# VectorE's order in a causal attention, and fetches, small operations and a choice moved in a second attention

**Trace summary.** How to read it: one execution, slowest core, us unless ns; L and a number is a source line. 1 busy time by engine, 2 the same in 40 slices (tenths; PEclk the granted TensorE clock), 3 DMA queues, 4 the chain that set the end, 5 groups by cost and what they waited for, 6 DMA issues and landing times.

```text
span 1265.5 us, 28863 instructions
## 1 busy us (share of the span) xinstructions
PE 1007.0 (80%) x9560; PEld 784.8 (62%) x9560; DVE 746.0 (59%) x2060; ACT 701.1 (55%) x2110; POOL 757.6 (60%) x1122
## 2 busy tenths in 40 slices
PE   2798988888889872999995668888888734999991
PEld 0455555554545541999994356666666633999991
DVE  1477776777777842444443276678987832444444
ACT  1377866766767651555562445666656532555550
POOL 6754555656565236565564467679998653655561
PEclk9999998989999995999997678889988966999996
DMA  7999970000000002677675999950000014667667
GB/s 261 389 389 389 329 257 12 11 10 12 11 16 13 8 18 80 177 195 196 197 204 176 384 390 390 404 114 14 12 17 19 18 32 118 191 200 200 189 179 199
DMA packets 121849, 203.15 MB, mean 161 GB/s; under 512 B 13280, under 2 KB 67224, under 8 KB 121574
## 3 DMA queue, kind: packets, MB, share of 16 engines
q1 hardware_dynamic: 107750, 182.25, 44.2%
q0 software_dynamic: 9728, 16.95, 3.9%
q10 hardware_dynamic: 4224, 2.10, 0.6%
HBM read 76.72 MB, written 127.65 MB: 161 GB/s over the span
## 4 chain that ended last, share of the span: by engine, by line
PE 34%; POOL 22%; issue 18%; DVE 12%; SPq 5%; ACT 4%; DMA 3%; POOLq 1%; another core or an unknown queue 0%; ACTq 0%; DVEq 0%
POOL rows_out L781 13%; PE bank L983 7%; PE bank L1326 4%; PE bank L1365 4%; PE bank L1286 3%; SPq L408 3%; POOL SETTLE L780 3%; DMA PT<-rows_out 2%; PE bank L1307 2%; PE bank L1281 2%; POOL rows_in L637 2%; SPq L718 2%; DVE NMP L1521 2%; PE bank L1344 2%; PE bank L520 1%
## 5 line engine op out<-in xcount | busy, mean ns | idle before, releaser
L806 ACT ACTIVATE QT<-bank,B 128x128 f32<-128x128 f32 x704 | 201.6, 369 | 183.8 <-PE bank L829 107.1
L1464 ACT ACTIVATE PT<-bank 128x512 f32<-128x512 f32 x320 | 187.7, 602 | 78.7 <-PE bank L1307 75.6
L781 POOL DMA_INDIRECT rows_out<-Y,XI x176 | 174.7, 993 | 89.8 <-POOL SETTLE L780 81.3
L829 PE MATMUL bank<-XIT,PT 128*128 128x128 f32 x1408 | 191.8, 280 | 1.8 <-issue 1.0
L840 PE MATMUL bank<-W,QT 128*128 x1408 | 187.2, 276 | 1.4 <-ACT QT L806 1.3
L829 PEld LDWEIGHTS bank<-XIT,PT 128*128 128x128 f32 x1408 | 173.9, 195 | 4.6 <-issue 2.2
L924 POOL TENSOR_TENSOR PT<-PT 128x512 f32<-128x512 f32 x128 | 157.2, 1261 | 31.6 <-ACT PT L1026 31.3
L840 PEld LDWEIGHTS bank<-W,QT 128*128 128x128 f32 x1408 | 171.9, 193 | 2.0 <-issue 2.0
L637 POOL DMA_INDIRECT rows_in<-XG,POS x128 | 126.8, 991 | 49.6 <-issue 36.0
L1326 PE MATMUL bank<-KT,QT 48*128 48x384 bf16 (+3 forms) x512 | 123.4, 312 | 7.3 <-DVE PX L1519 2.2
L1344 PE MATMUL bank<-QT,KT 50*128 50x384 bf16 (+3 forms) x512 | 124.0, 307 | 3.4 <-ACT PT L1464 2.6
(11 more groups left out here) (195 smaller groups left out, 2058.0 us busy)
## 6 DMA issues: line engine op xcount, KB each, us to landing
rows_in<-XI SPq DMA_DIRECT2D x32, 3120.0 KB, 28.7
PT<-in_w_dram SPq DMA_DIRECT2D x176, 256.0 KB
XI<-rows_in SPq DMA_DIRECT2D x176, 65.0 KB
W<-in_w2pack_dram SPq DMA_DIRECT2D x4, 1536.0 KB, 14.7
PT<-rows_out SPq DMA_DIRECT2D x24, 256.0 KB, 6.6
rows_in<-XI SPq DMA_DIRECT2D x2, 1560.0 KB
rows_out<-Y,XI POOLq DMA_INDIRECT x176
X<-in_h_dram SPq DMA_DIRECT2D x8, 256.0 KB, 5.0
```

Of the source, the lines that this page charges most:

```text
L781: pool.indirect_dma_start(out=rows_out, out_offset=bass.IndirectOffsetOnAxis(ap=XI_I[:, u, D + 1:D + 2], axis=0), in_=Y[:, u % 4, :], in_o ...
L806: a = act.activation(HT[:, u % 2, c, :], psH[u % 2][:, c * P:(c + 1) * P], ACT.Gelu, bias=B1[:, bass.ds(e * FC + c, 1)])
L829: mm = pe.matmul(psH[u % 2][:, c * P:(c + 1) * P], W1[:, u, c * P:(c + 1) * P], XIT[:, u % 2, :], start=True, stop=True)
L1464: act.activation(PT[:, m % PT_SLOTS, :], psB[m % 2][:, :], ACT.Exp, scale=float(D) ** -0.5).then_inc(exp_done, 1)
```

**Timings so far.**

| | us |
|---|---|
| three runs, median | 1279.46 (1275.76 to 1280.07) |
| the profiled execution, its time / its span | 1267.23 / 1265.5 |

**Reference program.**

```python
x = h                                                # 8 x 512 tokens, 128 wide
x = x + attn_a(layernorm(x))    # causal attention, 16 heads of 8, softmax over the tokens
x = x + ffn(layernorm(x))       # top 2 of 24 experts (128 -> 512 -> 128, gelu), gates, + its input
x = x + attn_b(layernorm(x))    # per token: 16 x 16 scores between the heads, softmax, values
x = x + ffn(layernorm(x))       # the same experts again
```

**Change tried.** In the causal attention, VectorE does `weigh`, `q2T_copy` and `add_attention` ahead of the `maxes` of their step, not behind them. In the attention across heads, SyncE's queue stores the empty rows two groups later, behind the fetches of groups 3 to 6; the two small operations ahead of the power in each layer norm, and `keep_more`, go from GpSimd to VectorE; and the first two operations of the choice, which stood within the slot's work on its tile, go to the end of the slot, with the four that stood there. One of the statistics of a routed group goes one slot earlier.

```diff
+        def add_eps(dve, n, stats, var_done, done):
+            dve.wait_ge(var_done, n + 1)
+            dve.tensor_scalar(stats[:, :, 0], stats[:, :, 0], -1.0, None, ALU.mult)
+            dve.tensor_scalar(stats[:, :, 1], stats[:, :, 1], EPS, None, ALU.add).then_inc(done, 1)
+        def power(pool, n, stats, rsd, shift, eps_done, power_done, done):
+            pool.wait_ge(eps_done, n - GROUPS + 1)
+            pool.tensor_tensor(rsd, stats[:, :, 1], NHALF[:, :], ALU.pow).then_inc(power_done, 1)
+            pool.wait_ge(power_done, n - GROUPS + 1)
+            pool.tensor_tensor(shift, stats[:, :, 0], rsd, ALU.mult).then_inc(done, 1)
...
-        def keep_more(pool, n):
+        def keep_more(dve, n):
...
@@ experts_sp: SyncE's queue, behind the experts' last result
                 fetch(sp, ph, g, 0)
                 if ph == 0:
                     fetch(sp, ph, g, 1)
-                    if 1 <= g <= GROUPS // 2:
+                    if 3 <= g <= GROUPS // 2 + 2:
                         sp.wait_ge(f_refill, 2)
-                        empty_rows(sp, 1, g - 1)
+                        empty_rows(sp, 1, g - 3)
@@ attb_pool: GpSimd, attention across heads
-                        group_deviation(pool, GROUPS + g + 1, (g + 1) % 2)
+                    group_power(pool, GROUPS + g + 1, (g + 1) % 2)
+                if s % GT == 3 and routed(g - 1):
+                    route_power(pool, GROUPS + g - 1)
...
-                if s % GT == 3 and routed(g - 1):
-                    wait(pool, r_xadd, GROUPS + g - 1)
-                    route_deviation(pool, GROUPS + g - 1)
-                    keep_more(pool, GROUPS + g - 1)
@@ attb_dve: VectorE, attention across heads
-                if s % GT == 2 and routed(g - 2):
-                    route_top(dve, GROUPS + g - 2, 0)
...
-                if s % GT == 2 and routed(g - 2):
-                    route_top(dve, GROUPS + g - 2, 1)
...
                     dve.wait_ge(f_done, g + 3)
+                    dve.wait_ge(b_xs, max(GT * (g + 1), 0))
                     for i in range(6):
                         group_stats(dve, GROUPS + g + 2, GT * (g + 2), g % 2, i)
+                    add_eps(dve, GROUPS + g + 2, MEAN[:, g % 2 * GT:g % 2 * GT + GT, :], f_var, f_eps)
+                if s % GT == 1 and routed(g - 1):
+                    dve.wait_ge(b_x, GT * (g - 1) + 2)
+                    route_stats(dve, GROUPS + g - 1, GT * (g - 1), 0)
                 if s % GT == 2 and routed(g - 2):
-                    for i in range(2, 6):
+                    for i in range(6):
                         route_top(dve, GROUPS + g - 2, i)
                 if s % GT == 2 and routed(g - 1):
                     dve.wait_ge(b_x, GT * g)
-                    for i in range(6):
+                    for i in range(1, 6):
                         route_stats(dve, GROUPS + g - 1, GT * (g - 1), i)
+                    add_eps(dve, GROUPS + g - 1, MEG, r_var, r_eps)
+                if s % GT == 0 and routed(g - 2):
+                    keep_more(dve, GROUPS + g - 2)
@@ VectorE, causal attention
             def slot(n, u, k):
+                if k == 0 and unit(u - 3):
+                    weigh(u - 3)
+                if k == 2 and unit(u - 1):
+                    q2T_copy(u - 1)
+                if k == 4 and u % 4 == 2 and 0 <= (u - 6) // 4 < BATCH:
+                    add_attention((u - 6) // 4)
                 if unit(u):
                     maxes(n, u, k)
                 if k == 9 and unit(u):
                     m_parts(u)
-                if k == 2 and unit(u - 1):
-                    q2T_copy(u - 1)
-                if k == 4 and u % 4 == 2 and 0 <= (u - 6) // 4 < BATCH:
-                    add_attention((u - 6) // 4)
-                if k == 0 and unit(u - 3):
-                    weigh(u - 3)
```

More of the change, by code:

```diff
@@ L188, in hybrid_layer @@
         r_more = sem("r_more")
+        f_eps = sem("f_eps")
+        r_eps = sem("r_eps")
+        bf_pow = sem("bf_pow")
+        br_pow = sem("br_pow")
         r_xg = sem("r_xg")
@@ L463, in group_deviation, with group_power, route_power @@
             deviation(pool, n, MEAN[:, group, :], RSD[:, group], SHIFT[:, group], f_var, f_pow, f_rstd)
+        def add_eps(dve, n, stats, var_done, done):
[7 more added lines that the diff above has]
+            pool.tensor_tensor(shift, stats[:, :, 0], rsd, ALU.mult).then_inc(done, 1)
+        def group_power(pool, n, par):
+            group = slice(par * GT, (par + 1) * GT)
+            power(pool, n, MEAN[:, group, :], RSD[:, group], SHIFT[:, group], f_eps, bf_pow, f_rstd)
+        def route_power(pool, n):
+            wait(pool, r_xg, n)
+            wait(pool, r_xadd, n)
+            power(pool, n, MEG, RSG[:, :], SHG[:, :], r_eps, br_pow, r_rstd)
         def route_stats(dve, n, T0, i):
@@ L606, in route_rows @@
                 dve.tensor_copy(POS[:, par, :, :], POSF[:, :, :]).then_inc(r_pos, 1)
-        def keep_more(pool, n):
-            wait(pool, r_xadd, n)
-            pool.wait_ge(r_rstd, n + 1)
-            pool.tensor_scalar(RSG1[:, :], RSG[:, :], 1.0, None, ALU.add).then_inc(r_more, 1)
+        def keep_more(dve, n):
+            wait(dve, r_xadd, n)
+            dve.wait_ge(r_rstd, n + 1)
+            dve.tensor_scalar(RSG1[:, :], RSG[:, :], 1.0, None, ALU.add).then_inc(r_more, 1)
         def keep_scaled(act, n, T0):
@@ L929, in slot @@
                     products(T + 1, (s + 1) % RING)
-                if s % GT == 0:
-                    if 1 <= g + 1 < GROUPS:
-                        group_deviation(pool, GROUPS + g + 1, (g + 1) % 2)
[L933 to L936, removed]
+                if s % GT == 0 and 1 <= g + 1 < GROUPS:
+                    group_power(pool, GROUPS + g + 1, (g + 1) % 2)
+                if s % GT == 3 and routed(g - 1):
+                    route_power(pool, GROUPS + g - 1)
+                if s % GT == 0 and routed(g - 2):
+                    route_numbers(pool, GROUPS + g - 2, g % 2, GT * (g - 2))
+                if s % GT == 0 and 2 <= g + 2 < GROUPS:
+                    combine(pool, 0, g + 2, g % 2)
                 if s % GT == 1 and routed(g - 3):
                     route_settle(pool, GROUPS + g - 3)
-                if s % GT == 3 and routed(g - 1):
-                    wait(pool, r_xadd, GROUPS + g - 1)
-                    route_deviation(pool, GROUPS + g - 1)
-                    keep_more(pool, GROUPS + g - 1)
                 if s % GT > 0 and routed(g - 3):
@@ L945, in slot @@
                     route_send(pool, GROUPS + g - 3, (g - 3) % 2, rows)
-            group_deviation(pool, GROUPS, 0)
+            group_power(pool, GROUPS, 0)
             over_eights(slot)
@@ L1135, in attb_dve @@
                 group_stats(dve, GROUPS, 0, 0, i)
+            add_eps(dve, GROUPS, MEAN[:, 0:GT, :], f_var, f_eps)
             over_eights(slot)
```

**Forecast.** With no engine full throughout either attention, waits in program order were to set the pace: 16 + 12 + 6 = 34 us off 1279.5, or 1246 us, 8 times in 10 between 1230 and 1267.

**Outcome.** Change in run time: -4.4%.

| | before | after |
|---|---|---|
| ten runs, median, us | 1275.16 (1268.03 to 1284.32) | 1218.37 (1214.23 to 1229.65) |
| the profiled execution, time / span | 1267.23 / 1265.5 | 1217.48 / 1215.8 |

The ratio is 0.9562, 95% interval 0.9525 to 0.9599: some 56 us off, where 34 were forecast. The profiled execution of before is on the fast side of its runs and that of after close to its median, so the two traces differ by 49.7 us, somewhat less than the runs.

The account below looks back on a forecast made before the run.

Parts of the forecast that it names:

- the first and the last term: Fetch waits at the start of the attention across heads, 16 us; VectorE's order in the causal attention, 6 us.
- the one between: Steady groups of the attention across heads: 2 us a group over six groups, 12 us, with GpSimd bounding the gain.
- I count 16 of the 23.7 us: Start of the attention across heads: of GpSimd's 23.7 us in four waits for fetched results, 16 us would be gained.
- GpSimd, busy nine tenths there, then bounds the gain: Steady groups across heads: VectorE frees about 4 us a group, but GpSimd, giving up some 1.5 us, limits gain to 2.
- The maximum, now later, holds the scores two steps on, so most is given back: Causal attention: later maxima delay the scores, leaving a gain of 0.2 us for each of 32 units, 6 us.
- little from the weighing: Causal attention: moving the weighing ahead of the maxima gains little; no separate size was given.
- the range: Whole kernel's time: between 1230 and 1267 us, 8 times in 10.
- a cost of 160 ns for each: Attention across heads, VectorE: the new small operations were to cost some 0.8 us a group.

**Why the prediction held in direction and missed in size.**

The main cause of the measured outcome is the pair of the fetch order and the choice at the slot's end in the attention across heads. The kernel before with these two alone took 1237.98 us against 1274.46, ratio 0.9701, of the whole change's 0.9562. The causal order alone gave 0.9895; the product, 0.9599, is the upper end of the whole change's interval (0.9525 to 0.9599). The small operations moved from GpSimd gave 1.0020 alone (0.9991 to 1.0049), and what they add beside the rest these runs don't separate.

The forecast was a sum: 16 us for the fetches at the start of the attention across heads, 12 us for the groups behind, 6 us for the causal attention. The steps that failed are the first and the last term, which measured 23.3 and 11.6 us, and the mechanism of the one between, where GpSimd was to bound the gain.

**"I count 16 of the 23.7 us" for the fetches: too small.** From the reduction of tile 0 to that of tile 8 the traces went from 79.1 to 55.8 us, 23.3 us, and with the fetch order alone to the same 55.8. The four combines before, in which GpSimd adds a group's fetched results into X, began at 724.4, 758.5, 792.9 and 834.9 us, each right behind a wait for its fetch, and with the choice moved alone at 725.7, 759.3, 793.5 and 836.3: the fetches land in the rhythm of the empty rows ahead of them and pace the engines, whatever these do. The Trainium skill, page "DMA: Bandwidth & Descriptors", section "Queues, rings and completion order", says that each DMA engine consumes a ring's descriptors in their order. The landing times agree: the first three came some 34 us apart behind stores of 12.5 MB at 391 GB/s, the fourth 42 us later behind 14.0 MB.

The nearness of 23.3 to the 23.7 us of all four waits is chance. The waits were 14.12, 3.22, 2.00 and 4.37 us, and only the first two, 17.3 us, lie between tile 0 and tile 8. Some 6 us more, which the sum had at nothing, came off the tiles behind these two waits, where TensorE's clock had been low. From tile 3 to tile 4 and from tile 7 to tile 8, first the kernel before, then with the fetch order alone (length; busy us and number of instructions of TensorE, its weight loads, VectorE, ScalarE and GpSimd; TensorE's granted clock, DMA share, GB/s):

```profile
737.37:746.18 8.81, 8.44 (x45) 7.22 (x46) 5.88 (x8) 3.72 (x18) 4.92 (x4) 0.73 1.03 407
772.89:782.50 9.61, 9.24 (x36) 7.33 (x35) 5.86 (x9) 4.37 (x20) 6.42 (x9) 0.50 1.02 401
```

```profile
722.27:729.09 6.82, 6.40 (x45) 5.33 (x46) 5.88 (x8) 4.11 (x20) 4.92 (x4) 1.00 1.03 328
752.53:758.30 5.77, 5.35 (x37) 4.29 (x36) 5.74 (x9) 3.31 (x16) 5.09 (x5) 1.00 1.02 395
```

These two are 2.0 and 3.8 us shorter. The other two waits, 6.4 us, brought nothing by themselves: from tile 8 to tile 16 the kernel before took 78.3 us and the one with the fetch order alone 77.6, while VectorE's wait for the routing scores grew from 36.8 to 46.3 us. So a wait that goes was worth more than its length where TensorE ran slowly behind it, and nothing where the next wait took its place.

**The terms were added as if they were independent: they were not.** The choice moved alone gave 0.9960; the trace shows its gain lost in a wait for a fetch of 12.25 us, which was 4.37 us before. With the fetches ahead as well, tile 8 to tile 16 took 70.6 us in place of 78.3. The sum could count both only because both were in the change.

**"GpSimd, busy nine tenths there, then bounds the gain": not borne out, and the near size is luck.** The forecast had 2 us a group over six groups, 12 us; the traces have 13.1 us, but as 3.3 us in each of the four groups from tile 8 to tile 24, and 1.2 us behind. Relieving GpSimd alone gained nothing. With the fetch order and the choice alone, where GpSimd keeps all its small operations, the four groups took 36.8, 33.8, 34.6 and 38.9 us; with the whole change 37.5, 33.6, 34.8 and 34.9; before 40.9, 37.4, 38.1 and 37.5. Three of the four gained in full without the relief; whether the fourth needed it no run separates. The cost before was VectorE's stand in the middle of the slot, and what followed on TensorE. In the timeline of the kernel before:

```profile
922.08 0.27 DVE L545 TENSOR_TENSOR bank<-bank,GB 128x96 f32<-128x96 f32 x1 [3.10 <-PE bank L520]
...
923.11 2.28 DVE L1097 TENSOR_TENSOR QS<-bank,QK 128x2048 f32<-128x2048 f32 x1
...
925.44 3.78 PE L983 MATMUL bank<-QS,IDF 128*128 128x128 f32 x16 [3.47 <-DVE QS L1097]
```

VectorE waits 3.10 us for the scores, its products come late, TensorE stands for 3.47 us, and its sixteen matmuls then take 3.78 us where they take 2.05 in other slots. Stretches of the same time show why (columns as in the stretches above: the clock is the third number from the end):

```profile
919.00:922.00 3.00, 2.97 (x23) 2.41 (x21) 0.00 (x0) 2.20 (x6) 2.67 (x4) 1.00 0.13 44
922.00:925.00 3.00, 0.00 (x0) 0.00 (x0) 2.92 (x5) 2.31 (x12) 3.00 (x3) 0.66 0.00 0
925.00:928.00 3.00, 2.56 (x12) 2.56 (x13) 2.86 (x16) 1.46 (x8) 2.35 (x3) 0.50 0.07 22
928.00:931.00 3.00, 2.63 (x13) 1.99 (x13) 2.74 (x5) 0.49 (x2) 2.86 (x3) 0.70 0.14 44
```

TensorE stands idle, and the granted clock goes to 0.50, the lower of its two levels (1.2 of 2.4 GHz), so a wait of 3.1 us is followed by 1.7 us more of slow matmuls. Six groups of the kernel before have this pause of 3.47 us, and their sixteen matmuls behind it took 3.35 to 3.79 us. After the change the longest pause ahead of such matmuls in this group is 2.43 us, and the clock stays up there:

```profile
868.11 2.05 PE L1007 MATMUL bank<-PT,IDF 128*128 128x128 f32 x16 [2.43 <-DVE PT L1119]
```

```profile
862.60:865.00 2.40, 2.40 (x21) 2.02 (x19) 2.37 (x3) 1.89 (x6) 2.32 (x4) 1.00 0.05 10
865.00:868.00 3.00, 0.68 (x3) 0.28 (x2) 3.00 (x5) 3.00 (x16) 3.00 (x4) 1.00 0.00 0
868.00:871.00 3.00, 2.89 (x23) 2.67 (x24) 2.93 (x16) 1.72 (x10) 2.84 (x3) 1.00 0.00 0
```

From tile 12 to tile 24 the whole change ran at 1.00, the kernel before at 0.91 to 0.96. That the slow matmuls follow from the pause is read from the order in time; no run held the clock up by itself. The Trainium skill, page "TensorE: Matmul & The Clock Gate", section "HAM oscillation — how this bites in real kernels", describes this for a wait on a DMA: a wait that comes back with every tile can bring the clock down every time. The trace agrees, with 0.50 to 0.58 behind the pause in each of the six groups.

**"The maximum, now later, holds the scores two steps on, so most is given back": wrong.** With the copy of q2 alone ahead of its maximum, TensorE's waits ahead of the transposes fell from 21.8 to 9.3 us and those ahead of the scores rose only from 70.5 to 71.9; the stage was 7.8 us shorter, where 6 were forecast for the whole causal order. With the weighing and the adding moved too it was 11.1 us shorter. The 3.3 us between these two are no more than equal code differs by in this stage, so whether "little from the weighing" missed stays open. In the whole change the causal stage gave 11.6 us.

The balance: the forecast took 34 us off 1279.5. In the traces it was 49.7, with 7.3 us more at the start (23.3 against 16), 5.6 more in the causal attention, 1.1 more from tile 8 to 24, and 1.7 of scattered remains. The median of before in ten runs is 4.3 us below the one the sum started from, and the medians lie 7.1 us further apart than the two traces, which no trace explains. Together that leads from 1246 to 1218 us, below the range.

**What to carry to other kernels.**

A small transfer that something soon needs goes ahead of a large one on the same queue, but the waits that it ends need not count at their length: here 17.3 us of them gave some 23 us, and 6.4 us gave nothing until a second wait was moved too. Before adding up the gains of two changes, ask whether one is timed by something that the other removes: here a faster pace alone ran into the same fetch. An in-order engine's short side job belongs where its input has surely come; here a stand of 3.10 us in the middle of a loop was followed by 1.7 us more of matmuls at TensorE's lower clock.

**What the runs showed of the hardware that was not expected.**

TensorE's pause of 3.47 us was followed by matmuls at the clock's lower level, one of 2.43 us after the change was not. The length alone doesn't tell: in the same run a pause of 2.44 us, at 903.07 us, was followed by sixteen matmuls at 0.66, and with the fetch order and the choice alone one of 3.09 us, at 977.57 us, by sixteen at 1.00.

The same kind of small VectorE operation on 128x4 elements took from 160 ns (the second of a pair) to 468 ns on average, so a cost of 160 ns for each was too little. The long ones end with GpSimd's multiplications. After the change, from 670 to 1010 us, nine operations of L472, L618 and L639 took over 0.4 us, and each ends 0.03 or 0.04 us behind one of them, as here:

```profile
856.55 4.91 POOL L951 TENSOR_TENSOR PT<-PT 128x512 f32<-128x512 f32 x4
...
858.80 2.69 DVE L618 TENSOR_SCALAR EXP<-EXPD 128x4 f32<-128x4 f32 x1
```

With the small operations alone, one that had moved to VectorE took 5.50 us in this way. That VectorE was held by GpSimd is read from these ends; no run tried it by itself.
